# Deformable convolution: offset convolution with three long taps two units ahead, offsets split inside the steps, tile copies on ScalarE

## What was changed

The offset convolution no longer has nine taps with block-diagonal weights over 128 partitions. SyncE stores the padded image in DRAM, in four quarters, each as soon as VectorE has normalised it, and loads for each unit three row-shifted copies side by side in partitions (`rows3`, 96 partitions). Three taps, each of four matmuls (one to an image, 96 rows, 32 columns of output), then give the same sum, two units ahead instead of one. ScalarE makes the offsets' activations after a unit's last step instead of after step 10. VectorE's split of the offsets is cut in four parts, behind steps 4, 7, 10 and 13. The output convolution's nine taps come in steps 4, 6, 7, 9, 10, 12, 13, 15 and 16, none after the steps. The four tile copies of a unit go from VectorE to ScalarE, and in step 14 ScalarE makes the tent (with a drain and a Relu). The separate path for far units is adapted, and its semaphores are shared by the two groups.

```diff
+CONV_AT = (4, 6, 7, 9, 10, 12, 13, 15, 16)
+RELU = (14,)
...
+                for r in range(4):
+                    sp.wait_ge(pad_ready, g * 4 + r + 1)
+                    if r == 0:
+                        sp.wait_ge(borders, g + 1)
+                    rows = slice((r * H // 4 + 2 * (r > 0)) * PADW, ((r + 1) * H // 4 + (2 if r < 3 else 4)) * PADW)
+                    sp.dma_start(pad_dram.rearrange("b c k -> (b c) k")[:, rows], bbuf[:, rows]).then_inc(pad_stored, 16)
...
+                def conv_rows(n, i, first=False):
+
+                    if not first:
+                        sp.wait_ge(cof_mm, n)
+                        sp.sem_inc(sp_turn, 1)
+                    for dr in range(3):
+                        sp.dma_start(rows3[dr * C:(dr + 1) * C],
+                                     pad_dram.rearrange("b c k -> c b k")[:, :, bass.ds((i * TS + (dr + 1)) * PADW, TS * PADW)])\
+                          .then_inc(rows3_loaded, 16)
...
+                def unit(n, i, u, first=False, rows=True, last=False):
+                    if rows:
+                        conv_rows(n + 3, i + 3)
+                    if not last:
+                        channels(n + 1)
+                    if not first:
+                        store_y(n - 1, i - 1, 1 - u)
+
+                sp.wait_ge(pad_stored, 64 * (g + 1))
...
-                def unit(n, i, u, first=False, last=False):
+                def unit(n, i, u, first=False, more=True):
+                    if not first:
+                        act.wait_ge(val_mm, n * len(PAIRS))
                     for j in range(ND):
                         act.wait_ge(d_mm, n * ND + (j + 1))
                         if j or not first:
 
                             act.wait_ge(samp_ready, n * ND + (j - 1))
-                        act.activation(far[:, j % 2], ps[:, 2 + j % 2 * 2:4 + j % 2 * 2, :].rearrange("p a s -> p (a s)"),
-                                       ACT.Abs).then_inc(far_ready, 1)
+                        ins = act.activation(far[:, j % 2], ps[:, 2 + j % 2 * 2:4 + j % 2 * 2, :]
+                                             .rearrange("p a s -> p (a s)"), ACT.Abs)
+                        ins.then_inc(dist_ev, 1)
+                        if j < 4:
+                            act.wait_ge(pat_mm, n * 4 + (j + 1))
+                            act.activation(patch[:, 4 * j:4 * j + 4, :].rearrange("p q k -> p (q k)"), ps[:, 6 + j % 2, :],
+                                           ACT.Copy).then_inc(pat_ev, 1)
+                        if j in RELU:
+                            act.drain()
+                            act.activation(far[:, j % 2], far[:, j % 2], ACT.Relu, bias=1.0, scale=-1.0)\
+                               .then_inc(tents_made, 1)
...
-                        if j == K2 + 1 and not last:
-                            offsets(n + 1)
                     if not first:
                         result(n - 1, 1 - u)
+                    if more:
+                        offsets(n + 2)
...
-                dve.tensor_scalar(pad[:, 2:H + 2, 2:W + 2], pad[:, 2:H + 2, 2:W + 2], mv[:, 0:1], rstd[:, 0:1],
-                                  ALU.subtract, ALU.mult)
+                for r in range(0, H, H // 4):
+                    part = pad[:, r + 2:r + H // 4 + 2, 2:W + 2]
+                    dve.tensor_scalar(part, part, mv[:, 0:1], rstd[:, 0:1], ALU.subtract, ALU.mult).then_inc(pad_ready, 1)
...
                 def unit(n, i, u, first=False, last=False):
                     for j in range(ND):
-                        if j < 4:
-                            dve.wait_ge(pat_mm, n * 4 + (j + 1))
-                            dve.tensor_copy(patch[:, 4 * j:4 * j + 4, :].rearrange("p q k -> p (q k)"), ps[:, 6 + j % 2, :])\
-                               .then_inc(pat_ev, 1)
-
-                        dve.wait_ge(far_ready, n * ND + (j + 1))
-                        dve.tensor_scalar(far[:, j % 2], far[:, j % 2], -1.0, 0.0, ALU.add, ALU.min)
-                        dve.drain()
+                        if j in RELU:
+                            dve.wait_ge(tents_made, n * len(RELU) + (RELU.index(j) + 1))
+                        else:
+                            dve.wait_ge(dist_ev, n * ND + (j + 1))
+                            dve.tensor_scalar(far[:, j % 2], far[:, j % 2], -1.0, 0.0, ALU.add, ALU.min)
+                            dve.drain()
...
-                    if not last:
-                        split_off(n + 1, i + 1)
+                        if not last and j in (4, 7, 10, 13):
+                            split_off(n + 1, i + 1, (j - 4) // 3)
...
-                    ins = pe.matmul(ps[:, 0, :].rearrange("p (t r q) -> p t r q", r=TS, q=TS),
-                                    w("wof")[:, k * P:(k + 1) * P],
-                                    pad[:, bass.ds(i * TS + (k // 3 + 1), TS), k % 3 + 1:k % 3 + 1 + W]
-                                    .rearrange("p r (t q) -> p t r q", q=TS), start=(k == 0), stop=(k == K2 - 1))
-                    if k == K2 - 1:
+                        pe.wait_ge(rows3_loaded, (n + 1) * 48)
+                    for b in range(NB):
+                        ins = pe.matmul(ps[b * C:(b + 1) * C, 0, :].rearrange("p (t r q) -> p t r q", r=TS, q=TS),
+                                        w("wof3")[0:3 * C, k * CO:(k + 1) * CO],
+                                        rows3[:, b].rearrange("p (r c) -> p r c", r=TS)[:, :, k + 1:k + 1 + W]
+                                        .rearrange("p r (t q) -> p t r q", q=TS), start=(k == 0), stop=(k == 2))
+                    if k == 2:
                         ins.then_inc(cof_mm, 1)
...
-                        if j < K2 and not last:
-                            offset_tap(n + 1, i + 1, j)
-                        if j >= K2 and j % 2 and not first:
-                            conv_tap(n - 1, (j - K2) // 2)
-
-                    if not first:
-                        for k in range((ND - K2 + 1) // 2, K2):
-                            conv_tap(n - 1, k)
+                        if j in (1, 3, 5) and more:
+                            offset_tap(n + 2, j // 2)
+                        if j in CONV_AT and not first:
+                            conv_tap(n - 1, CONV_AT.index(j))
```

More of the change, by code:

```diff
@@ L67 @@
 WEIGHT = {"wq": 2 * P, "wkv": NB * HEADS * KV, "kvb": NB * HEADS * KV, "wos": NB * 4 * HEADS, "osb": 4 * HEADS, "qb": 2,
[L68 removed]
+          "pb": 1, "wp": P, "rel": NG * QK, "wof3": 3 * CO, "bof": 1, "bom": 1, "wcb": K2 * P, "wcv": 3 * C, "cb": 1, "gam": 1,
           "bet": 1}
@@ L102, in program @@
         y_dram = nc.dram_tensor("y_dram", (G, P, HW), F32).ap()
+        pad_dram = nc.dram_tensor("pad_dram", (NB, C, PADW * PADW), F32).ap()
         x_table = nc.dram_tensor("x_table", (NB, H, W * 2 * C), F32).ap()
@@ L193, in program @@
         y_sb = sb("y_sb", [P, 2, UN])
+        rows3 = sb("rows3", [3 * C, NB, TS * PADW])
         outside = sb("outside", [P, G * NU])
-        is_far = sb("is_far", [P, 3, NU])
+        is_far = work[:, 0:3 * NU].rearrange("p (a n) -> p a n", a=3)
         far_rank = sb("far_rank", [P, NU + 1], I32)
+        far_base = sb("far_base", [P, 1])
         mvy = sb("mvy", [P, G, 2])
@@ L229, in program @@
         cof_mm, off_ev, split, chan_loaded = (sem(n) for n in ("cof_mm", "off_ev", "split", "chan_loaded"))
+        borders = sem("borders")
+        pad_ready, pad_stored, rows3_loaded = sem("pad_ready"), sem("pad_stored"), sem("rows3_loaded")
         tiles_ready, pat_mm, pat_ev, mask_mm, mask_ev = (sem(n) for n in ("tiles_ready", "pat_mm", "pat_ev", "mask_mm", "mask_ev"))
-        d_mm, far_ready, samp_ready = (sem(n) for n in ("d_mm", "far_ready", "samp_ready"))
+        d_mm, dist_ev, tents_made, samp_ready = (sem(n) for n in ("d_mm", "dist_ev", "tents_made", "samp_ready"))
         val_mm, val_ev, conv_mm, y_ev, y_stat = (sem(n) for n in ("val_mm", "val_ev", "conv_mm", "y_ev", "y_stat"))
@@ L241, in program, with both @@
         xtab_stored = [[sem(f"xtab_stored{g}{u}") for u in range(2)] for g in range(G)]
-        f_cof, f_ev, f_off, f_turned, f_dist, f_hat, f_idx = (each(n) for n in (
+        def both(name):
+            return [sem(name)] * G
+        f_cof, f_ev, f_off, f_turned, f_dist, f_hat, f_idx = (both(n) for n in (
             "far_cof", "far_off_ev", "far_off", "far_turned", "far_dist", "far_hat", "far_idx"))
-        f_gath = [[sem(f"far_gathered{g}{r}") for r in range(TS)] for g in range(G)]
-        f_used, f_val, f_valt, f_valt_ev, f_y_mm, f_y, f_stat, f_stored, f_done = (each(n) for n in (
+        f_gath = [[sem(f"far_gathered{r}") for r in range(TS)]] * G
+        f_used, f_val, f_valt, f_valt_ev, f_y_mm, f_y, f_stat, f_stored, f_done = (both(n) for n in (
             "far_used", "far_val", "far_valt", "far_valt_ev", "far_y_mm", "far_y", "far_stat", "far_stored", "far_done"))
+        f_rows = both("far_rows")
         far_meet = [sem(f"far_meet{g}") for g in range(G)]
@@ L282, in far_units @@
```

(97 more changed lines are left out.)

17 lines of the change are left out of this document (1 added, 16 removed).

## The program it belongs to

```python
x = x + L0_conv(gn(x), ...)           # window attention with sampled keys and values
x = x + L1_conv(gn(x), ...)
# L1_conv, with K = 3, 32 channels in and out:
off = conv3x3(x, w_off) + b_off       # 27 channels: 18 offsets, 9 masks
o1, o2, m = split(off, 3, axis=1)
mask = sigmoid(m)
dy, dx = ...                          # 9 taps, each with its own place
val = bilinear(x, h - 1 + ky + dy, w - 1 + kx + dx) * mask     # zero outside
y = einsum('bckhw,ock->bohw', val, w) + b
yhat = (y - mean) * rsqrt(var + eps)  # over batch and space
out = relu(yhat * gamma + beta)
```

## Baseline

| what | value |
|---|---|
| time, median of 3 | 7211.32 us |
| the profiled execution's own time | 7215.24 us |
| its span | 7213.5 us |
| granted TensorE clock, mean | 0.894 |
| TensorE matmul busy | 5401.0 us (75%) |
| VectorE busy | 4843.3 us (67%) |
| ScalarE busy | 3505.5 us (49%) |
| absolute values, L746, in the whole span | 1152, 1187.6 us |
| multiplications into `samp`, L1062 | 1152, 797.5 us |
| offset taps, L1389, two passes to a tap | 1152, 700.7 us |
| mask multiplications, L1075 | 768, 364.9 us |
| highest rate of the DMA queues, in the last of 40 slices | 233 GB/s |

### Profiler output for the unedited kernel

How to read it: one execution, slowest core, us unless ns; L and a number is a source line. 1 busy time by engine, 2 the same in 40 slices (tenths; PEclk the granted TensorE clock), 3 DMA queues, 4 the chain that set the end, 5 groups by cost and what they waited for, 6 DMA issues and landing times.

```text
span 7213.5 us, 165451 instructions
## 1 busy us (share of the span) xinstructions
PE 5401.0 (75%) x58678; PEld 3063.8 (42%) x58679; DVE 4843.3 (67%) x7343; ACT 3505.5 (49%) x5547; POOL 2354.4 (33%) x2465
## 2 busy tenths in 40 slices
PE   5488888876688888885478888886588888888400
PEld 4255555543344444443345555554244444444200
DVE  6257676766688888887517666766578888888322
ACT  1366666642455555553156666663255555555201
POOL 0147777774000000000027777777200000000160
PEclk9799999986899999998789999997699999999755
DMA  4434444432100000001534444442300000000216
GB/s 165 123 95 103 101 98 102 97 65 67 55 15 15 15 15 15 13 13 74 139 112 96 102 99 99 101 97 33 104 12 14 14 14 15 15 15 15 106 44 233
DMA packets 614689, 490.84 MB, mean 68 GB/s; under 512 B 408224, under 2 KB 531104, under 8 KB 591392
## 3 DMA queue, kind: packets, MB, share of 16 engines
q1 hardware_dynamic: 494880, 399.88, 19.5%
q0 software_dynamic: 70144, 76.69, 5.0%
q10 hardware_dynamic: 49536, 12.58, 0.8%
HBM read 328.88 MB, written 134.81 MB: 64 GB/s over the span
## 4 chain that ended last, share of the span: by engine, by line
PE 36%; DVE 15%; issue 12%; DVEq 10%; POOL 9%; DMA 7%; ACT 7%; SPq 3%; ACTq 1%; PEldq 0%; POOLq 0%; PEld 0%
PE ps L1389 9%; POOL work L524 7%; PE ps L1321 6%; PE ps L1443 5%; DVEq L1059 3%; PE ps L1274 3%; SPq L448 2%; ACT work L746 2%; PE ps L1416 2%; POOL abuf L562 2%; DVE work L980 2%; DVE work L974 2%; DVE mx L978 2%; PE ps L1237 2%; PE ps L1426 2%
## 5 line engine op out<-in xcount | busy, mean ns | idle before, releaser
L524 POOL DMA_INDIRECT work<-kv_table,idx_st x2048 | 2045.7, 999 | 922.9 <-issue 649.0
L746 ACT ACTIVATE work<-ps 128x1024 f32<-128x1024 f32 x1152 | 1187.6, 1031 | 1222.4 <-PE ps L1443 1137.5
L1321 PE MATMUL ps<-work,bbuf 128*128 128x256 f32 x4096 | 1118.4, 400 | 276.7 <-ACT work L659 269.5
L544 POOL COPY small<-bbuf 128x512 f32 (+1 forms) x256 | 157.0, 614 | 2903.2 <-PE ps L1416 2754.6
L1058 DVE TENSOR_SCALAR work<-work 128x1024 f32<-128x1024 f32 x1152 | 794.6, 690 | 314.0 <-ACT work L746 314.0
L1321 PEld LDWEIGHTS ps<-work,bbuf 128*128 128x128 f32 x4096 | 714.0, 193 | 524.9 <-issue 441.2
L1443 PE MATMUL ps<-chan,sel 128*64 128x256 bf16 x9216 | 741.6, 284 | 254.0 <-DMA chan<-bbuf 125.6
L666 ACT ACTIVATE bbuf<-ps 128x512 f32<-128x512 f32 x1024 | 612.7, 599 | 540.3 <-PE ps L1321 477.7
L1443 PEld LDWEIGHTS ps<-chan,sel 128*64 128x64 bf16 x9216 | 422.0, 111 | 1041.3 <-ACT work L746 762.2
L1062 DVE TENSOR_TENSOR abuf<-work 128x512 f32<-128x512 f32 x1152 | 797.5, 692 | 90.2 <-issue 8.5
L1389 PE MATMUL ps<-bbuf,wgt 128*128 (+1 forms) x1152 | 700.7, 693 | 34.9 <-DVEq L275 34.9
(11 more groups left out here) (182 smaller groups left out, 7338.0 us busy)
## 6 DMA issues: line engine op xcount, KB each, us to landing
bbuf<-rows_dram SPq DMA_DIRECT2D x128, 1024.0 KB, 5.3
kv_table<-work SPq DMA_DIRECT2D x32, 1024.0 KB, 5.3
bbuf<-wpos_dram SPq DMA_DIRECT2D x256, 128.0 KB
work<-kv_table,idx_st POOLq DMA_INDIRECT x2048
chan<-bbuf SPq DMA_DIRECT2D x768, 32.0 KB, 1.8
y_dram<-y_sb SPq DMA_DIRECT2D x65, 256.0 KB, 2.0
abuf<-x SPq DMA_DIRECT2D x8, 2048.0 KB, 14.0
kvs_dram<-abuf SPq DMA_DIRECT2D x512, 32.0 KB
```

Of the source, the lines that this page charges most:

```text
L524: pool.indirect_dma_start(gat[:, u, s, :], None, kv_entries, bass.IndirectOffsetOnAxis(ap=idx_st[:, u, s:s + 1], axis=0))\
L746: act.activation(far[:, j % 2], ps[:, 2 + j % 2 * 2:4 + j % 2 * 2, :].rearrange("p a s -> p (a s)"), ACT.Abs).then_inc(far_ready, 1)
L1321: last = pe.matmul(ps[:, 5 + q % 2, f * UC:(f + 1) * UC], arow[:, v, (2 * q + f) * W:(2 * q + f + 1) * W], hat[:, v, 1, :], start=True, st ...
```

## Forecast, written ahead of the run

VectorE was taken to limit nearly everywhere: a unit of 40 us instead of 46.7 saves 430 us over 64 units, and the image store adds 60. From 7211 us before, it predicted 6850 us, between 6750 and 6990.

## Measured

New time over old: 0.9598, so faster.

The changed kernel takes 6921.47 us (median of 4 runs, 6918.88 to 6928.42) against 7212.11 us for the kernel before on the same chip (7210.74 to 7214.19): ratio 0.9598, 95% interval 0.9582 to 0.9615, so 291 us faster.

The account below looks back on a forecast made before the run.

Parts of the forecast that it names:

- TensorE paces steps 0 to 8, with an offset tap of 1.15 us in each: Kernel before, steps 0 to 8: TensorE sets the pace, each step holding a tap of two overlapping 0.685 us passes.
- The four matmuls of a new tap overlap in separate columns, so six of nine taps are gone: Offset convolution on TensorE: six of nine taps are removed, provided a new tap's four matmuls overlap in separate columns.
- The other side that the prediction gave: New taps' matmuls do not overlap: three taps cost 13.8 us instead of 10.4, kernel about 7260 us; slower given 0.03.
- VectorE becomes the limit nearly everywhere: Changed unit: VectorE bounds nearly all of it, with 17 steps of 1.39 us and one of 0.7, together 24.3 us.
- The last transfers end before the mask multiplications do, so the tail shrinks: After the steps: offsets' transfers (7.5 us) may start 3.7 us before the last `samp`, ending just before the mask multiplications.
- 40.0 us for a new unit, 46.7 for an old one, 430 us over 64 units: Whole unit: 38.1 us of summed terms plus about 2 for waits gives 40, which is 6.7 less than before.
- 2 us of stalls: Unit's steps: about 2 us added for engines waiting for each other, above all the first four with their cold clock.
- 30 us a group for storing the padded image: Before each group's units: storing 8.9 MB takes 38 us at 233 GB/s, partly under normalisation; 30 a group, 60 in all.

## Looking back

### Why the prediction was right, and where its terms were off

**The main cause is the offset convolution's time on TensorE.** With the four larger parts of the change undone (nine taps' work, copies and split on VectorE after the steps, last output taps after the steps) the kernel took 7214.7 us, the old time. With only the three short taps put back it took 6944.6 us. That is 270 us, where the whole change gives 291. The other three parts add 23 us on top of it. The shares depend on the order: the split moved into the steps alone, with the nine taps' work still there, took 91 us off (7124.0 us).

The prediction gave 6850 us with a range of 6750 to 6990; measured are 6921.5. Point by point:

- *TensorE paces steps 0 to 8, with an offset tap of 1.15 us in each.* Right, and it is the heart of the gain. With the short taps put back alone the steps went from 34.9 to 30.4 us and VectorE waited for ScalarE's distances for 3.7 us of 700 instead of 50.7. With the work of nine taps put back into the changed kernel, a unit went from 40.9 to 44.4 us and these waits from 31 to 101 us.
- *The four matmuls of a new tap overlap in separate columns, so six of nine taps are gone.* Right. Eight matmuls took 1.09 to 1.19 us, as two took before (1.05 to 1.26 us at the same clock); the taps' busy time in 700 us fell from 168 to 60 us. The Trainium skill (TensorE: Matmul & The Clock Gate, Measured speedup vs the span model) has 2.38 times for three column tiles. This trace agrees in kind and shows close to 4 for four tiles of 32 columns in float32: the four took the time of one full-width matmul, pass for pass. The other side that the prediction gave, matmuls that do not overlap and 7260 us, did not come. Its price was not added up: 3.4 us more a unit would by itself be 218 us over 64 units, about 7430 us.
- *VectorE becomes the limit nearly everywhere.* This held for the steps with the short taps alone, where VectorE waited 3.7 us of 700 for distances and the unit took 41.0 us. In the changed kernel it holds less: with the copies' 2.8 us off VectorE the unit still takes 40.9 us, and VectorE waits 31 us of 700 for distances and 39 us for values. Putting the copies back on VectorE cost 0.4 us a unit (6948.0 us). A removed 0.69 us is worth that much only where no other engine is just behind. In steps 0 to 3 others are, as far as the timeline shows: a step there takes 1.7 us, of which ScalarE works 1.6 (1.02 and 0.59), and TensorE works 2.4 us in one that has an offset tap (0.63, 0.66 and 1.09 to 1.19). This is read from the timeline and was not tried by itself.
- *The last transfers end before the mask multiplications do, so the tail shrinks.* Right: the next unit's first matmul came 8.3 us after the last `samp` on average instead of 10.6, and waited for the mask multiplications. With the split put back after the steps of the changed kernel it was 10.7 us again, and the kernel took 7066.4 us. But with the short taps alone, where the tail is also 10.7 us, the kernel is at 6944.6 us. So 145 us is not the split's share of the gain: it is what the split costs after the steps once the output taps are in the early steps and the copies on ScalarE. Which of those two makes the difference wasn't tried, and it stays open. The two kernels differ in the steps, 32.6 us against 30.4. TensorE's clock does not explain it: steps that ran at the full clock (1.00) took 31.6 us in the slower kernel, while the faster one took 30.4 with a granted clock of 0.72 in the first 6 us.
- *40.0 us for a new unit, 46.7 for an old one, 430 us over 64 units.* This is the step that was mis-sized. The old 46.7 was read from one pair of rows; old units alternate between about 45 and 47 us, and the two groups' whole stretches give 46.0. That 0.7 us is 45 us over 64 units. The new unit takes 41.1, and its 1.1 us more are another 70. Its steps fit, 32.5 us against 32.9 in the sum with its 2 us of stalls, but in part by luck: the stalls were laid on the first steps and TensorE's cold clock, and the clock is full there now (1.00 in the first 6 us). VectorE waited about 1.8 us a unit for distances, and its operations beside GpSimd's copies were slower (722 instead of 692 ns on average for the multiplications into `samp`, 706 instead of 690 for the tents, an estimated 0.8 us a unit). The tail did not fit, 8.3 us on average against 7.2. TensorE paused 3.8 us before the values, and the granted clock over the tail alone was 0.78 in one of 7.9 us and 0.69 in one of 8.7 us, where it was 1.00 before. In the shorter one the mask multiplications waited three times for values (1.30, 0.32, 0.29 us). So 4.9 us a unit, 315 us (155.4 + 159.5) instead of 430.
- *30 us a group for storing the padded image.* Too much: the first step comes 16.1 us later in each group, 32 us instead of 60. The store was priced at 38 us at 233 GB/s, the highest rate of the page before. It ran at 400 GB/s (from 1838.5 to 1860.8 us, where the kernel does little else), so the row loads could start 24.8 us after the normalisation began. The first of them took 5.8 us more, but the 18 matmuls' 11.2 us of the first offset convolution before fell to 5.4.
- The two errors partly cancel: 115 us too much gain and 28 us too much cost.
- *The output taps moved into the steps.* The sum gave them no price, and in sum they have next to none: with the last four after the steps again, 6927.1 us. Two effects cancel. In that kernel TensorE ends them late, 0.9 us behind the last `samp` in one unit, but it has had no pause, keeps the full clock (1.00) in the tail and makes the values in 4.9 us instead of 5.8, so the tail is 7.9 us instead of 8.3. Its lower clock falls in the first steps instead, and these take 33.4 us a unit instead of 32.5.

### What to carry to other kernels

When three engines pass two buffers round, find the one that paces each step, from what the others wait for in that step, and cut there first: six of nine offset taps taken off TensorE were worth 270 us, and the copies taken off VectorE, which in the changed kernel's units is as busy as TensorE (592 and 591 us of 700), 27 us. Sizes add only between parts that lie on different limits, so a change of several parts is judged with each part alone and each part undone; here the four undos sum to 375 us for a gain of 291. Before multiplying a unit's time by the number of units, take the mean of many units, not one pair of rows: neighbouring units of the kernel before differ by about 2 us. A rate read in one stage, as the 233 GB/s, need not be that of another: the store ran at 400.

A convolution with few output channels gains from stacking shifted copies of the input in partitions: three taps with 96 rows and 32 columns did what nine with block-diagonal weights had done, since matmuls in separate columns overlap.

### What the runs showed of the hardware

VectorE slows while GpSimd copies. In the changed kernel between 2200 and 2900 us, VectorE's tents (L1121) took 0.69 us when no tile copy of GpSimd (L591) ran at the same time and 0.84 us on average, up to 0.94, when one did; the multiplications into `samp` (L1125) 0.69 and 0.87 us, up to 0.99. Timeline of the changed kernel:

```profile
2298.05 0.61 POOL L591 COPY small<-bbuf 128x512 f32 x1 [0.53 <-PE ps L1485]
2298.21 0.99 DVE L1125 TENSOR_TENSOR abuf<-work 128x512 f32<-128x512 f32 x1 [0.15 <-issue]
...
2300.32 0.73 POOL L591 COPY small<-bbuf 128x512 f32 x1 [1.65 <-PE ps L1485]
...
2300.66 0.94 DVE L1121 TENSOR_SCALAR work<-work 128x1024 f32<-128x1024 f32 x1
```

Before, these copies fell beside VectorE's own tile copies out of PSUM, which kept their 0.69 us; the tents, which met them for less than 0.2 us, kept 0.68. ScalarE's copies at the same time are not the reason: VectorE's operations that met only one of these kept 0.69 us. The Trainium skill (GPSIMD Engine Reference, Specifications) says that the two engines share SBUF interfaces and get in each other's way when VectorE runs in a mode with two ports or reads two inputs in SBUF. The trace agrees for the multiplications into `samp`, which read two inputs in SBUF, and for the tile copies, which read PSUM and were not slowed; that the tents run in such a mode no run here shows.

The dip of TensorE's clock moved with its pause. The granted clock is given as a share of 2.4 GHz, and its lower level is 1.2 GHz. Stretches of the profile, before (between units, first two steps):

```profile
2412.00:2423.00 11.00, 6.06 (x261) 4.03 (x259) 10.61 (x21) 0.69 (x1) 0.00 (x0) 1.00 0.15 36
2423.00:2429.00 6.00, 6.00 (x36) 3.04 (x36) 3.19 (x6) 2.05 (x2) 1.23 (x2) 0.72 0.12 44
```

After:

```profile
2287.00:2296.00 9.00, 6.32 (x264) 5.91 (x264) 7.08 (x14) 0.83 (x2) 0.00 (x0) 0.81 0.13 33
2296.00:2302.00 6.00, 6.00 (x60) 3.07 (x56) 4.29 (x6) 5.32 (x8) 2.50 (x4) 1.00 0.12 44
```

The changed kernel with the last four output taps after the steps again, a tail and the first steps of a unit:

```profile
2336.95:2344.70 7.75, 5.66 (x261) 3.94 (x259) 5.80 (x14) 1.94 (x3) 0.00 (x0) 1.00 0.14 34
...
2304.00:2308.00 4.00, 4.00 (x32) 1.98 (x26) 2.44 (x5) 3.14 (x4) 1.37 (x2) 0.59 0.17 66
```

The columns are the stretch, its length, the busy time of TensorE, its weight loads, VectorE, ScalarE and GpSimd, then the granted clock, the DMA share and GB/s. Before, the clock was full between the units and 0.72 in the first two steps; after, it was 0.81 between the units, behind TensorE's pause of 3.8 us, and full in the first steps. With the last output taps after the steps again the pause before the values is gone, and the clock is as before: full in the tail, 0.59 in the first 4 us of steps. That is one edit, so the place of the output taps decides where the lower clock falls.
